# Three of eight token chunks transposed by the DMA instead of TensorE, in a BitNet layer

**Trace summary.** One profiled execution on the slowest core, in us unless ns is written; L12 is line 12 of the kernel. 1 busy time (PEld: TensorE's weight loads), 2 busy tenths in 40 slices (PEclk: granted clock), 3 DMA queues, 4 the chain that ended last, 5 costly groups with the idle time before them and its releaser, 6 DMA issues. The chain is left out here.

```text
span 3161.1 us, 47332 instructions; the slowest of 8 cores (3152.9 to 3161.1 us)
## 1 busy us (share of the span) xinstructions
PE 3046.0 (96%) x17686; PEld 1550.3 (49%) x18034; DVE 1167.8 (37%) x1739; ACT 1041.2 (33%) x1020; POOL 410.4 (13%) x453
## 2 busy tenths in 40 slices
PE   6999999999999999999999989999987999999998
PEld 3444444444444444444444434454444556666664
DVE  4222222235222226666311115444366534332222
ACT  4010101022112224444311101121224667888890
POOL 0000000011111110000111102222211111010003
PEclk9999999999999999999999999999999999999999
DMA  8877766779998888888899945666642343332326
GB/s 205 166 153 159 147 153 154 158 147 199 209 214 194 188 190 199 189 194 185 196 218 219 197 121 193 190 204 218 205 142 75 107 115 96 95 88 61 74 55 193
DMA packets 142973, 510.91 MB, mean 162 GB/s; under 512 B 23584, under 2 KB 26016, under 8 KB 127392
## 3 DMA queue, kind: packets, MB, share of 16 engines
q1 hardware_dynamic: 98976, 352.65, 36.6%
q0 software_dynamic: 41472, 146.82, 29.1%
q10 hardware_dynamic: 2304, 8.39, 0.9%
HBM read 566.52 MB, written 79.69 MB: 204 GB/s over the span
## 5 line engine op out<-in xcount | busy, mean ns | idle before, releaser
L363 PE MATMUL f_pg<-xA,ring 128*128 128x512 bf16 x2756 | 634.3, 380 | 6.9 <-ACT xA L427 3.8
L373 PE MATMUL f_pu<-xA,ring 128*128 128x512 bf16 x2761 | 632.5, 379 | 2.9
L1124 ACT ACTIVATE a_pp<-a_psc 128x1024 bf16<-128x1024 f32 x544 | 555.1, 1023 | 213.6 <-PE a_psc L1100 185.6
L363 PEld LDWEIGHTS f_pg<-xA,ring 128*128 128x128 bf16 x2816 | 275.8, 98 | 336.7 <-issue 7.2
L373 PEld LDWEIGHTS f_pu<-xA,ring 128*128 128x128 bf16 x2816 | 275.5, 98 | 332.3 <-issue 0.3
L541 DVE SCALAR_TENSOR_TENSOR hdnT<-f_pu,c_us,f_sg 128x512 bf16<-128x512 f32 x176 | 132.1, 751 | 737.7 <-PE f_pu L373 731.4
L1061 PE MATMUL a_pm<-xA,ring 128*128 128x512 bf16 x1265 | 368.2, 384 | 22.8 <-DVE rb L1154 15.5
L437 ACT ACTIVATE f_sg<-f_pg,c_gs 128x512 bf16<-128x512 f32 x176 | 120.9, 687 | 795.3 <-PE f_pg L363 794.9
L1080 PEld LDWEIGHTS a_pv<-vaug,a_pp 128*128 128x128 bf16 x4352 | 291.4, 98 | 139.5 <-issue 25.9
L1080 PE MATMUL a_pv<-vaug,a_pp 128*128 128x129 bf16 x4352 | 339.7, 221 | 11.7 <-DVE a_pvs L1172 9.0
L1100 PE MATMUL a_psc<-qb,kT 128*128 128x512 bf16 x974 | 300.2, 380 | 9.4 <-PEq L725 3.5
(11 more groups left out here) (97 smaller groups left out, 1906.3 us busy)
## 6 DMA issues: line engine op xcount, KB each, us to landing
ring<-tern SPq DMA_DIRECT2D x184, 512.0 KB, 5.2
ring<-gu_w POOLq DMA_DIRECT2D x176, 512.0 KB, 7.5
f_xw<-at_w SPq DMA_DIRECT2D x80, 1024.0 KB, 7.8
f_xw<-x_perm SPq DMA_DIRECT2D x32, 1024.0 KB, 6.6
ring<-dn_w POOLq DMA_DIRECT2D x64, 512.0 KB, 9.9
tern<-f_xqb SPq DMA_DIRECT2D x40, 512.0 KB, 9.2
f_xT<-xT_own SPq DMA_DIRECT2D x32, 512.0 KB, 7.8
res_scr<-f_xT SPq DMA_DIRECT2D x32, 512.0 KB, 8.2
```

Of the source, the lines that this page charges most:

```text
L363: mm = t.matmul(pg[E % 2][:], wt[:, dt, :], xnT[:, dt, tc * 512:(tc + 1) * 512], start=(dt == 0), stop=(dt == NDT - 1))
L373: mm = t.matmul(pu[E % 2][:], wt[:, dt, :], xnT[:, dt, tc * 512:(tc + 1) * 512], start=(dt == 0), stop=(dt == NDT - 1))
L1124: a.activation(pp[n % 4][:], psc[n % 2][:], AF.Exp).then_inc(s_exp, 1)
```

**Old kernel.**

- time, median of three runs: 3162.77 us (3162.12 to 3164.8)
- time of the profiled execution: 3162.62 us
- its span, slowest core: 3161.1 us (cores: 3152.9 to 3161.1)
- granted TensorE clock of the cores: 0.994 to 0.997
- TensorE busy: 3046.0 us (96%)
- ScalarE busy: 1041.2 us (33%)
- DMA, mean: 162 GB/s

**Reference program.**

```python
def bitlinear(x, W):
    sw = jnp.mean(jnp.abs(W)) + 1e-05
    Wq = jnp.clip(jnp.round(W / sw), -1.0, 1.0) * sw
    sx = 127.0 / jnp.clip(jnp.max(jnp.abs(x), axis=-1, keepdims=True), 1e-05, None)
    xq = jnp.clip(jnp.round(x * sx), -128.0, 127.0) / sx
    return jnp.einsum('bsd,od->bso', xq, Wq)

q = apply_rope(bitlinear(xn, Wq)...)   # 16 heads of 128
k = apply_rope(bitlinear(xn, Wk)...)   # 4 heads
v = bitlinear(xn, Wv)...
# causal softmax(q k^T / sqrt(128)) v, then bitlinear(out, Wo)
...
# ffn: (silu(xn gate^T * gate_s) * (xn up^T * up_s)) down^T * down_s
```

**Patch.** Who transposes the chunks 4, 5 and 6.

The positions whose predecessor has 24 groups (`by_dma`: positions 1, 3 and 5, which are the chunks 4, 5 and 6) are no longer loaded as row tiles, transposed on TensorE and copied by ScalarE. ScalarE's queue issues, behind the last V group of the chunk ahead (position 7 of its 24), 16 transposing DMAs from `xq_scr` into `xqT`, each of 512 tokens x 128 features, and TensorE waits for all 16 before the chunk's first group. The other positions keep their way, with their blocks numbered anew (`nth`).

```diff
--- before.py
+++ after.py
@@ -698,6 +698,11 @@
             pend += [gidx[("k", c, h)] + 1 for h in range(4)] + [gidx[("v", c, 3)] + 1] * 4
             if c < 3:
                 pend += [gidx[("q", c, h)] + 1 for h in range(16)]
+
+
+        by_dma = [p for p in range(1, 8) if ngs[p - 1] == 24]
+        nth = {p: n for n, p in enumerate(p for p in range(8) if p not in by_dma)}
+
         def turn(pos, ng):
 
             first = max(0, ng - 9)
@@ -708,6 +713,7 @@
         v_no = {g: n for n, g in enumerate(g for g in groups if g[0] == "v")}
         st = ExitStack()
         s_tr, s_ev = s_xtr, s_xev
+        s_xd = sem("k_xd")
         s_cs, s_mm, s_rp, s_va, s_ad = (sem("k_cs"), sem("k_mm"), sem("k_rp"), sem("k_va"),
                                         sem("k_ad"))
         s_dg, s_bc, s_tab, s_one, s_qs = (sem("k_dg"), sem("k_bc"), sem("k_tab"), sem("k_one"),
@@ -725,10 +731,11 @@
             with nc.Block() as block:
                 @block.sync
                 def _(e):
-                    def xq_load(n):
+                    def xq_load(p, j):
+                        n = 4 * nth[p] + j
                         if n >= 8:
                             e.wait_ge(s_tr, 2 * (n - 3))
-                        e.dma_start(out=xqt[n % 4][:], in_=xq_scr[tiles[n]]).then_inc(s_xq[n % 4], 16)
+                        e.dma_start(out=xqt[j][:], in_=xq_scr[tiles[4 * p + j]]).then_inc(s_xq[j], 16)
 
                     def q_store(c):
                         e.wait_ge(s_ad, rope_no[("q", c, NH - 1)] + 1)
@@ -743,10 +750,10 @@
                                 e.wait_ge(s_mm, pend[n - 8])
                                 e.dma_start(out=ring[n % 8][:].rearrange("p a b -> p (a b)"),
                                             in_=tern[k]).then_inc(s_w2[n % 8], 16)
-                            if p + 1 < 8:
+                            if p + 1 in nth:
                                 for j, at in enumerate((1, 3, 4, 4)):
                                     if k == ng - 8 + at:
-                                        xq_load(4 * (p + 1) + j)
+                                        xq_load(p + 1, j)
                         if p and corder[p - 1] < 3:
                             q_store(corder[p - 1])
                     for k in range(8):
@@ -777,8 +784,10 @@
                         m, c, h = g
                         p = corder.index(c)
                         pos, ng = G - gidx[("k", c, 0)], ngs[p]
-                        if pos == 0:
-                            t.wait_ge(s_ev, 8 * (p + 1))
+                        if pos == 0 and p in nth:
+                            t.wait_ge(s_ev, 8 * (nth[p] + 1))
+                        elif pos == 0:
+                            t.wait_ge(s_xd, 16 * NDT * (by_dma.index(p) + 1))
                         if G >= 5:
                             old = groups[G - 5]
                             if old[0] == "v":
@@ -808,15 +817,25 @@
                         if p + 1 < 8:
                             if pos == 5:
                                 scale_rows(p + 1)
-                            for T in turn(pos, ng):
-                                transposes(8 * (p + 1) + T)
+                            if p + 1 in nth:
+                                for T in turn(pos, ng):
+                                    transposes(8 * nth[p + 1] + T)
 
                 @block.scalar
                 def _(a):
-                    def evac(T):
-                        tl, g = T // 2, T % 2
+                    def xq_in(p):
+                        if p >= 2:
+                            a.wait_ge(s_mm, gidx[("k", corder[p - 1], 0)])
+                        rows = xq_scr[4 * corder[p]:4 * corder[p] + 4].rearrange("b p f -> (b p) f")
+                        for dt in range(NDT):
+                            a.dma_start_transpose(out=xqT[p % 2][:, dt, :],
+                                                  in_=rows[:, dt * 128:(dt + 1) * 128]
+                                                  ).then_inc(s_xd, 16)
+
+                    def evac(p, T):
+                        tl, g = T // 2 - 4 * nth[p], T % 2
                         a.wait_ge(s_tr, T + 1)
-                        a.activation(xqT[tl // 4 % 2][:, g * 8:(g + 1) * 8,
+                        a.activation(xqT[p % 2][:, g * 8:(g + 1) * 8,
                                                 (tl % 4) * 128:(tl % 4 + 1) * 128],
                                      ptr[g][:].rearrange("p (a b) -> p a b", b=128),
                                      AF.Identity).then_inc(s_ev, 1)
@@ -830,9 +849,11 @@
                             a.activation(vaug[:, tl, :, 0:128],
                                          pgr[G % 5][:].rearrange("p (a b) -> p a b", b=128),
                                          AF.Identity, scale=stokv[:, tl:tl + 1]).then_inc(s_va, 1)
-                        if p + 1 < 8:
+                        if p + 1 in nth:
                             for T in turn(pos, ng):
-                                evac(8 * (p + 1) + T)
+                                evac(p + 1, 8 * nth[p + 1] + T)
+                        elif p + 1 < 8 and pos == 7:
+                            xq_in(p + 1)
                         if p == 6 and pos == 0:
                             a.wait_ge(s_qs, 16)
                             for i in range(2):
```

**Forecast.** The prediction took TensorE to set the pace in the projections and in the attention stage behind. Taking 24 blocks at 0.45 us, 10.8 us, from 3162.8 us gave 3152 us, range 3149 to 3200; faster 0.62, same 0.10, slower 0.28.

**Outcome.** New time over old: 1.0233, so slower.

The changed kernel takes 3232.2 us (median; 3226.6 to 3256.9, four runs) against 3162.8 us (3162.1 to 3164.8, three runs): a ratio of the means of 1.0233, 95% interval 1.0168 to 1.0299. It is slower, by some 2.3%; whether by as much as 2%, the interval leaves open.

A forecast was written before the change was run, and what follows sets the result against it.

The forecast's parts named there:

- I take it that a chunk fits: DMA beside the Q groups: a chunk's 2 MB of transposes, 7 to 96 us of all engines, would finish within 55 us.
- The terms of the gain: TensorE in the projections: 24 blocks of eight transposes removed at 0.45 us each, 10.8 us gained, lasting through the attention stage.
- The strongest way to the other side: Chunk starts: small pieces priced near whole packets, transposes 80 us, three waits of some 25 us, near 3227 us; slower 0.28.
- That engines are half free: DMA in a stretch with Q groups: weight loads hold about half the engines (0.56), leaving 25 to 28 us free.

**Why the prediction of a faster kernel was wrong.**

**The main cause.** Three times in the projection stage TensorE stands still until the 16 transposing DMAs of the next token chunk have landed: 69.9 us on the slowest core, with up to 26.4 us at once. They land late because they run while all cores read their Q weights from HBM at full size. In that mix a 256-byte packet of a transpose lasted 58 ns instead of the 18 to 23 of the experiments, the 16 issues took 70.7 us instead of 22 to 28, and weight loads of 512 KB took 15.2 us to land instead of the 5.7 us of the kernel before. Taking away any one part of the mix took the wait away: plain copies in the same pieces with all weight loads, 3155.6 us; transposes with half of the bytes of the Q weight loads, 3154.6 us; transposes with the weights copied from SBUF by the same queue in the same packets, 3158.3 us (the kernel before took 3165.6 us beside the first of these and 3163.1 us beside the others). With all bytes kept and the later weight loads held until the transposes had landed, the 16 issues took at most 26.0 us.

**The step that failed: "I take it that a chunk fits".** The prediction bounded the 2 MB of a chunk between 7 us (by bytes) and 96 us (each 256-byte piece at the price of a mean packet), set 25 to 28 us of free engine time and 55 us of Q groups against it, and assumed that it fits. Counted as engine time, it does: with the weights coming from SBUF the transposes took 21.7% of the 16 engines in 55 us, 12 us, and 13.50 MB went through on core 6 where the changed kernel moved 10.42 MB. The sum left out that the two kinds of traffic can slow each other: it priced each as if alone, and a packet of a transpose then lasted 58 ns beside the full loads. No row of the kernel before held a transposing DMA, so no row bore that assumption.

**The terms of the gain.** 192 transposes taken from TensorE at 0.45 us per block of eight were to be worth 10.8 us, and that was right. On core 6 TensorE took 119.38 us from the first Q group of chunk 0 to that of chunk 1 before the change (1921.63 to 2041.01 us) and 115.80 us with plain copies, which it did not wait for (1919.59 to 2035.39 us): 3.58 us less, 10.7 us for three chunks. The times of the whole kernel scatter more, one run of each variant: 10.0 us faster than the kernel before with plain copies, 11.5 us with 1/16 of the bytes of the Q loads, 8.6 us with half of them, 4.9 us with the weights from SBUF. On the slowest core the sum of the spans closes thus: 3161.1 - 10.8 + 69.9 = 3220.2 us, and 3229.0 were measured. Of the 8.8 us left, 6.8 are the three restarts: between the same two groups the changed kernel took 144.24 us, 28.4 more than the one with plain copies, of which 26.4 are the wait, and the other two restarts cost 2.7 and 2.0 us beyond their waits. Most of that is the clock: the granted clock stood at 0.50 (1.2 GHz) when TensorE came back from each wait, and at the first its opening group took 5.30 us instead of 3.45. The last 2.0 us are not traced.

**The strongest way to the other side** was named with 3227 us (slower was given 28%) and a reason: small pieces cost nearly a whole packet, so each chunk lasts 80 us and waits 25 us. The time came out at 3232 us, the chunk lasted 81.6 us, and the waits were 26.4, 24.1 and 19.4 us. The reason was wrong all the same: in a plain copy, beside all the weight loads, the same pieces cost 17.7 ns each, not 190. The closeness of 80 and 81.6 us is luck, and an outcome that fits a forecast does not confirm its mechanism.

**That engines are half free says little about room.** The share of 0.56 in a stretch with Q groups was read as 25 to 28 us to spare. That stretch, 2004 to 2060 us, holds K and V groups until 2041.01 us; the other stretch that the prediction looked at, 1920 to 1946 us, lies where the transposes were to run and has a share of 0.80. From 1923 to 1978 us SyncE's queue alone, with eight row tiles of which the change takes out four, held in the kernel before:

```profile
q1 hardware_dynamic: 3456, 12.58, 71.4%
```

That leaves about 16 us, still more than the 12 us that the transposes took beside loads from SBUF, so this reading alone would not have shown the waits. With half the bytes of the Q loads the transposes were issued in 21.5 to 25.5 us, with all of them in 50 to 74 us at the first chunk: the price jumps, and a mean share does not show where.

**What stays open.** The core's own reads from HBM are not enough. In the changed kernel, later, when the cores were out of step, core 3 issued its 16 beside its own full weight loads in 25.65 us, with packets of 50.5% x 16 x 30 us / 8704 = 28 ns, and core 5 at its third chunk in 24.1 us, while the cores 0 and 2, overlapping with it in time, took 57.2 and 69.9 us. Transposes of all cores at once are not enough either: with the later weight loads held, all eight issued theirs in step, in at most 26.0 us. While core 3 was quick (2050 to 2072 us) SyncE's queues of the other seven moved 2.0 to 4.2 MB each; where all eight were slow (1925 to 1947 us) each moved 3.4 to 4.3 MB. This points to the neighbours' traffic but does not show it; whether their weight loads alone would do, or only with their transposes, is not separated, and one core alone was not tried. Nor do the records tell what in the transposing makes it suffer from HBM reads where a plain copy of the same pieces does not.

The Trainium skill, page "Advanced Engine Details and Errata", section "X-Bar Transpose (TRN2)", says that transposing DMAs are as fast as regular ones on this chip. By that rule alone the change would have come out near the 3152 us forecast, as the plain copies did with 3155.6 us. The traces agree with it only where the full HBM loads are not beside the transposes: 18.3 ns a packet and 21.7 us for 16 issues beside small loads, against 17.7 ns and 21.6 us for plain copies. Beside the full loads they do not (58 ns and 70.7 us, the plain copies the same 17.7 ns), and the measurement decides.

**What to carry to other kernels.**

Before work moves from a busy engine to the DMA, see what the DMA does in that very stretch on all cores: with all eight cores in step, transposing DMAs beside full weight loads from HBM took two to three times as long to issue as beside loads of half the bytes (50 to 74 us against 21.5 to 25.5), and the loads slowed with them. The arithmetic of bytes, pieces and free engine share did not show this; one run with the transfer made plain, and one with its company taken away, did. If such a transfer stays, give it more time: started some 26 us earlier, its waits were gone (3161.3 us against 3165.6 before, one run of each), though ScalarE, held up by the issues, then kept TensorE waiting once for 5.8 us.

**What was unexpected of the hardware.**

- The slowing is a matter of the mix. Transposes: 18.3 ns a packet beside small loads, 22.1 ns beside half loads, 21.9 ns beside full loads from SBUF, 58 ns beside full loads from HBM. Plain pieces of 256 bytes beside full loads from HBM: 17.7 ns.
- One transposing DMA of 128 KB held ScalarE's queue for a median of 1.26 us even beside small weight loads, so 2 MB took some 21 us to issue, about 100 GB/s; plain copies in the same pieces took 20.0 to 29.4 us. In the changed kernel one transposing DMA held the queue for a median of 3.03 us on the slowest core, with up to 13.0 us.
- Cores that ran within 8.2 us of each other before lay 69 us apart after the change, with the same program and the same sizes, and which core came last changed from one execution to the next (6, 7, 4, 2).
